# The keys' work moved from the first stage into the first FFN, and the recurrence shared between VectorE and GpSimd

**Trace summary.** One profiled execution on the slowest core, in us unless ns is written; L12 is line 12 of the kernel. 1 busy time (PEld: TensorE's weight loads), 2 busy tenths in 40 slices (PEclk: granted clock), 3 DMA queues, 4 the chain that ended last, 5 costly groups with the idle time before them and its releaser, 6 DMA issues. The chain is left out here.

```text
span 1081.0 us, 17338 instructions
## 1 busy us (share of the span) xinstructions
PE 865.8 (80%) x6353; PEld 536.8 (50%) x6353; DVE 649.7 (60%) x1383; ACT 523.8 (48%) x862; POOL 380.7 (35%) x335
## 2 busy tenths in 40 slices
PE   5875669997530777788888888778789899999997
PEld 3434436665310656656454455445445556555554
DVE  5967624446882677727435367765766666844444
ACT  3555524442210787715567844356346677433332
POOL 4977123332256355520214483200155324300000
PEclk9785589998765899989698999999899999999999
DMA  5022077781013677641203344211235453533332
GB/s 165 31 73 71 1 243 235 223 262 63 1 77 127 194 236 237 203 160 47 59 2 89 117 121 157 74 45 38 66 121 173 133 158 122 175 93 99 102 102 83
DMA packets 60430, 129.12 MB, mean 119 GB/s; under 512 B 9507, under 2 KB 25265, under 8 KB 60354
## 3 DMA queue, kind: packets, MB, share of 16 engines
q1 hardware_dynamic: 55746, 119.17, 35.6%
q0 software_dynamic: 4608, 8.94, 2.2%
HBM read 83.95 MB, written 48.27 MB: 122 GB/s over the span
## 5 line engine op out<-in xcount | busy, mean ns | idle before, releaser
L1463 PE MATMUL ps<-turned_buf,W 128*128 128x512 f16 x576 | 137.9, 391 | 8.3 <-POOL W L783 6.0
L2220 DVE SCALAR_TENSOR_TENSOR ctx_sb<-ps,ctx_sb 128x512 f32<-128x512 f32 x96 | 66.3, 691 | 128.6 <-PE ps L1463 87.6
L1463 PE MATMUL ps<-turned_buf,wb 128*128 128x512 f16 x576 | 135.3, 385 | 3.9 <-POOL wb L783 3.8
L780 POOL TENSOR_SCALAR W<-W 128x768 f32<-128x768 f32 x32 | 69.6, 2174 | 143.4 <-ACT wb L1063 73.9
L1051 ACT ACTIVATE ctxT<-ctx_sb 128x512 f16<-128x512 f32 x96 | 60.3, 628 | 118.7 <-DVE ctx_sb L2220 118.5
L2227 DVE TENSOR_TENSOR ctxT<-ctx_sb,ctxT 128x512 f16<-128x512 f32 x96 | 68.9, 718 | 64.1 <-ACT ctxT L1051 63.6
L1043 ACT ACTIVATE ctx_sb<-ps 128x512 f32<-128x512 f32 x96 | 57.2, 596 | 86.1 <-PE ps L1463 85.9
L1406 PE MATMUL ps<-turned_buf,W 128*128 128x512 f16 x360 | 90.4, 407 | 7.4 <-DVE W L2172 4.9
L1463 PEld LDWEIGHTS ps<-turned_buf,W 128*128 128x128 f16 x576 | 56.2, 101 | 74.4 <-issue 9.1
L1463 PEld LDWEIGHTS ps<-turned_buf,wb 128*128 128x128 f16 x576 | 55.9, 99 | 66.6 <-issue 5.5
L768 POOL DMA_INDIRECT slots<-arena x64 | 62.2, 972 | 59.9 <-ACT arena L1114 49.1
(11 more groups left out here) (396 smaller groups left out, 1751.9 us busy)
## 6 DMA issues: line engine op xcount, KB each, us to landing
W<-in_w SPq DMA_DIRECT2D x79, 384.0 KB, 3.8
arena<-seats SPq DMA_DIRECT2D x32, 288.0 KB
kept<-W SPq DMA_DIRECT2D x24, 384.0 KB, 4.2
kept<-wb SPq DMA_DIRECT2D x24, 384.0 KB, 4.2
W<-kept SPq DMA_DIRECT2D x24, 384.0 KB, 3.0
wb<-kept SPq DMA_DIRECT2D x24, 384.0 KB, 3.1
wb<-in_w SPq DMA_DIRECT2D x16, 384.0 KB, 4.0
seats<-k_norm SPq DMA_DIRECT2D x8, 720.0 KB, 5.4
```

The lines of the kernel that those rows point to most:

```text
L780: link(nc.gpsimd.tensor_scalar(W[:, n % 2, :], W[:, n % 2, :], WSCALE, None, ALU.mult))
L1463: last = nc.tensor.matmul(bank(4 + n), w4[k % 4][:, w, n * D + c * P:n * D + (c + 1) * P], x16[:, i, c, half * HALF:(half + 1) * HALF], st ...
L2220: nc.vector.scalar_tensor_tensor(h_g[:, g % 2, :], bank(5), 1.0 / WSCALE, h_s[:, g % 2, :], ALU.mult, ALU.mult).then_inc(sem("gated"), 1)
```

**Timings so far.**

- time, median of 3 runs: 1093.78 us (1085.85 to 1093.92)
- the profiled execution: time / span: 1082.81 us / 1081.0 us
- mean granted TensorE clock: 0.905
- PE busy: 865.8 us (80%)
- DVE busy: 649.7 us (60%)
- ACT busy: 523.8 us (48%)
- POOL busy: 380.7 us (35%)

**Task.**

```python
# layer 0: x += tanh(g) * wkv(layernorm(x), ctx); the recurrence, per feature, over the 128 steps
def step(carry, kv_t):
    aa, bb, pp = carry
    kt, vt = kv_t
    ww = u + kt
    q = jnp.maximum(pp, ww)
    e1 = jnp.exp(pp - q)
    e2 = jnp.exp(ww - q)
    y_t = (e1 * aa + e2 * vt) / (e1 * bb + e2)
    ww2 = pp + w
    q2 = jnp.maximum(ww2, kt)
    e1b = jnp.exp(ww2 - q2)
    e2b = jnp.exp(kt - q2)
    return (e1b * aa + e2b * vt, e1b * bb + e2b, q2), y_t
# layer 0 FFN: 8 experts of 176 hidden units, softmax router, top 2, and a shared expert of 352
# layer 2: keys and values of ctx by Wk, Wv; the keys are RMS-normalised per head (32 heads of 8)
# layer 2 FFN: two of the eight experts get low-rank additions (Ga Gb, Ua Ub, Da Db) to their weights
# layer 3: keys and values of ctx by wkv + bkv (16 heads of 16); wq and wp are rounded to int8 with
#          one scale per output channel
...
```

**Change tried.** DVE's recurrence loses the four clamping passes on each half (ACT now makes them as Relu of either sign, and one exponential over two of them), and POOL makes the numerator while DVE makes the denominator and the reciprocal. The norms, splits and turns of the keys leave the first stage: DVE and ACT do the norms and splits in pieces beside tiles 1 to 13 of layer 0's FFN, PE and ACT turn and copy them in three groups (6, 6 and 4) later, and the int8 rounding of wq and wp goes beside the same FFN. The low-rank additions are made on PE on top of the weight tile, in four buffers that are all loaded at once. The clearing of the DRAM rows comes early, in 12 pieces. The shared expert's tiles come first in layer 0's FFN, so that the router's weights are sent and read back from the fourth tile on. x is loaded in two halves, and the loops over the FFN's tiles are unrolled. The diff, cut to its core:

```diff
--- before.py
+++ after.py
...
 
 
 E0, F0, FS0 = 8, 176, 352
+SHARED0 = -(-FS0 // P)
 E1, F1 = 32, 128
 E2, F2 = 8, 256
 E3, F3 = 8, 512
-NT0 = -(-(E0 * F0 + FS0) // P)
+NT0 = E0 * F0 // P + SHARED0
...
         THIRD = dict(scores=4 * B, probs=4 * B, weighed=8 * B, oT=2 * B, o_turn=B, o_read=B, q_turn=B)
         SET_UP = dict(ident=1, mhalf=2, edges=7, idents=9, ones=10, earlier=12, v_ones=14, zeros=15)
-        KEYS_BEFORE = (2, 6)
-
-        K2_ORDER = (0, 4, 1, 5, 2, 6, 3, 7)
+        EXPS_AT = ((0, 0), (0, 1), (1, 0), (1, 1))
+        WKV_TURN_AT = (4, 6)
+        FOLD_AT = (1, 2, 3, 4, 5)
+        ZERO_PIECES = (8, 4)
+        ZERO_FIRST = 7
+        KEY_BANKS = (0, 1, 2, 3, 0, 1, 4, 5, 6, 7, 4, 5, 6, 7, 4, 6)
...
         @block.sync
         def _(sp):
-            sp.dma_start(x[:, :, :], a["x"].rearrange("b s d -> s b d")).then_inc(sem("x_in"), 16)
+            for h in range(2):
+                sl = slice(4 * h, 4 * h + 4)
+                sp.dma_start(x[:, sl, :], a["x"].rearrange("b s d -> s b d")[:, sl, :]).then_inc(sem("x_in", h), 16)
...
+            for e in range(LORA_E):
+                sp.dma_start(lora[e * LORA_R:(e + 1) * LORA_R, :, :], a["lora"][:, e]).then_inc(sem("lora_in"), 16)
             for k in range(LORA_T):
...
-                    sp.wait_ge(sem("folded_out"), 16 * k)
-                if k % (F2 // P) == 0:
-                    if k:
-                        sp.wait_ge(sem("fold_mm"), k)
-                    sp.dma_start(lora[:, :, :], a["lora"][:, k * P // F2]).then_inc(sem("lora_in"), 16)
-                sp.dma_start(fold, a["w2"][k]).then_inc(sem("fold_in"), 16)
-                sp.wait_ge(sem("fold_sum"), k + 1)
-                sp.dma_start(folded[k], fold).then_inc(sem("folded_out"), 16)
-            sp.wait_ge(sem("folded_out"), 16 * LORA_T)
+                sp.dma_start(fold[k], a["w2"][k]).then_inc(sem("fold_in", k), 16)
             sp.dma_start(wr[:, :, :], a["wr"]).then_inc(sem("late_in"), 16)
-            sp.wait_ge(sem("kv_mm"), 2 * B)
-            sp.dma_start(wq2[:, :, :], a["wq2"]).then_inc(sem("late_in"), 16)
             sp.dma_start(bq3[:, :], a["bq3"].partition_broadcast(P)).then_inc(sem("late_in"), 16)
             sp.dma_start(bp3[:, :], a["bp3"].partition_broadcast(P)).then_inc(sem("late_in"), 16)
             sp.dma_start(mask8[:, :, :].rearrange("p b s -> p (b s)"),
                          a["mask"].rearrange("b s -> (b s)").partition_broadcast(P)).then_inc(sem("late_in"), 16)
-
             sp.wait_ge(sem("set_up"), SET_UP["ones"])
...
                 sp.dma_start(W[:, slot, :], src).then_inc(sem("w_in", slot), 16)
 
-            def clear(i):
-
-                if i == 0:
-                    sp.wait_ge(sem("set_up"), SET_UP["zeros"])
-                no_rows = k_norm[:, 0:2, :, :].rearrange("p k b h -> p (k b h)")
-                for rows, wide in ((seats, ROW), (slots, D)):
+            def zero_pieces():
+
+                sp.wait_ge(sem("set_up"), SET_UP["zeros"])
+                for rows, wide, pieces in ((seats, ROW, ZERO_PIECES[0]), (slots, D, ZERO_PIECES[1])):
                     j = rows.shape[0] // P
-                    lo, hi = j * i // NT0, j * (i + 1) // NT0
-                    sp.dma_start(rows.rearrange("(j p) d -> p j d", p=P)[:, lo:hi, :],
-                                 no_rows[:, 0:wide].unsqueeze(1).to_broadcast((P, hi - lo, wide))).then_inc(sem("seats_zero"), 16)
+                    for i in range(pieces):
+                        lo, hi = j * i // pieces, j * (i + 1) // pieces
+                        sp.dma_start(rows.rearrange("(j p) d -> p j d", p=P)[:, lo:hi, :],
+                                     no_rows[:, 0:wide].unsqueeze(1).to_broadcast((P, hi - lo, wide))).then_inc(sem("seats_zero"), 16)
+                        yield
+
+            def fold_back(k):
+
+                sp.wait_ge(sem("fold_read"), 2 * (k + 1))
+                sp.dma_start(folded[k], fold[k]).then_inc(sem("folded_out"), 16)
+
+            def early():
+
+                zeros = zero_pieces()
+                for _ in range(ZERO_FIRST):
+                    next(zeros)
+                fold_back(0)
+                fold_back(1)
+                sp.wait_ge(sem("folded_out"), 16 * 2)
+                for i in range(2):
+                    sp.dma_start(W[:, i, :], a["w0"][i]).then_inc(sem("w_in", i), 16)
+                for _ in zeros:
+                    pass
+                sp.wait_ge(sem("kv_mm"), 2 * B)
+                sp.dma_start(wq2[:, :, :], a["wq2"]).then_inc(sem("wq2_in"), 16)
+                fold_back(2)
+                fold_back(3)
+                sp.wait_ge(sem("folded_out"), 16 * LORA_T)
+
+            def for_later():
+
+                sp.wait_ge(sem("wkv_y"), 2)
+                sp.dma_start(wq_f, a["wqp3"]).then_inc(sem("wqp_in"), 16)
 
             def loads_0():
-                sp.wait_ge(sem("wi"), 2)
 
                 for i in range(NT0):
                     if i >= 2:
                         w_load(a["w0"][i], i % 2, i - 1)
                         sp.wait_ge(sem("h_full"), 2 * i - 2)
+                    if i == SHARED0:
+                        routed_out()
                     for lo, hi, row in PIECES[i]:
                         sp.dma_start(wb[lo:hi, i % 2, :], routed[0][row].partition_broadcast(hi - lo))\
                             .then_inc(sem("wb_in", i % 2), 16)
...
-            routed_out()
+            early()
             loads_0()
...
+            def wkv(c, k):
+
+                pool.wait_ge(sem("wkv_exp"), 2 * c + k + 1)
                 pool.wait_ge(sem("ctxT_ready"), 4)
...
+                nc.gpsimd.tensor_tensor(wk_ev[c][:, k, :], wk_e[:, c, k + 1, :], v, ALU.mult).then_inc(sem("wkv_ev"), 1)
...
             inv_sqrt(0)
-            for b in range(B):
-                if b in KEYS_BEFORE:
-                    wkv(KEYS_BEFORE.index(b))
-                keys(b)
-                if b % 2:
-                    fold_lora(b // 2)
-            scale_diagonals()
-            refine_norms()
-            norm_k2(0)
-            for b in range(B // 2):
-                if b + 1 < B // 2:
-                    norm_k2(b + 1)
-                lo_k2(b)
+            def numerator(c):
+
+                num, e1 = wk_d[c][:, 1, :], wk_e[:, c, 3, :]
+                pool.wait_ge(sem("wkv_aa"), c + 1)
+                link(nc.gpsimd.tensor_tensor(num, e1, wk_aa[:, 0:LW], ALU.mult))
+                pool.wait_ge(sem("wkv_ev"), 2 * c + 2)
+                nc.gpsimd.tensor_tensor(num, num, wk_ev[c][:, 1, :], ALU.add).then_inc(sem("wkv_num"), 1)
+
+            for c, k in EXPS_AT:
+                wkv(c, k)
+                if k == 1:
+                    numerator(c)
             inv_sqrt(1)
             weigh_hidden()
...
+            def wkv_exp(c, k):
+
+                n = 2 * c + k + 1
+                act.wait_ge(sem("wkv_arg"), n)
+                for e, sign in ((2 * k, -1.0), (2 * k + 1, 1.0)):
+                    ins = nc.scalar.activation(wk_e[:, c, e, :], wk_d[c][:, k, :], ACT.Relu, scale=sign)
+                ins.then_inc(sem("wkv_relu"), 1)
+                act.wait_ge(sem("wkv_relu"), n)
+                nc.scalar.activation(wk_e[:, c, 2 * k:2 * k + 2, :], wk_e[:, c, 2 * k:2 * k + 2, :], ACT.Exp, scale=-1.0)\
+                    .then_inc(sem("wkv_exp"), 1)
...
             for b in range(B):
-                sl = b % 2
-                if b in KEYS_BEFORE:
-                    wkv_exp(KEYS_BEFORE.index(b))
                 act.wait_ge(sem("kv_mm"), 2 * b + 1)
-                if b >= 2:
-                    act.wait_ge(sem("k2_ms"), b - 1)
-                nc.scalar.activation(k_sq[:, sl, :], ps[:, 6, 0:D], ACT.Square).then_inc(sem("kv_out"), 1)
                 nc.scalar.activation(k_raw[:, b, :], ps[:, 6, 0:D], ACT.Copy).then_inc(sem("kv_out"), 1)
                 nc.scalar.activation(v2[:, b, :, 0:DH2], ps[:, 6, D:2 * D].rearrange("p (h d) -> p h d", d=DH2), ACT.Copy)\
                     .then_inc(sem("kv_out"), 1)
 
                 act.wait_ge(sem("kv_mm"), 2 * b + 2)
-                if b >= 1:
-                    act.wait_ge(sem("k3_turn"), b)
-                nc.scalar.activation(k3_raw[:, :], ps[:, 5, 0:D], ACT.Copy).then_inc(sem("kv_out"), 1)
-                for i in (0, 2):
-                    nc.scalar.activation(k3_st[:, :, i, :], ps[:, 5, 0:D].rearrange("p (h d) -> p h d", d=DH3), ACT.Copy)\
-                        .then_inc(sem("kv_out"), 1)
+                nc.scalar.activation(k3_of(b), ps[:, 5, 0:D], ACT.Copy).then_inc(sem("kv_out"), 1)
                 nc.scalar.activation(v3[:, b, :, 0:DH3], ps[:, 5, D:2 * D].rearrange("p (h d) -> p h d", d=DH3), ACT.Copy)\
                     .then_inc(sem("kv_out"), 1)
-                if b >= 1:
-                    k3_out(b - 1)
-                if b % 2:
-                    fold_copy(b // 2)
-            k3_out(B - 1)
-            k2_guess()
-
-            act.wait_ge(sem("wi_turn"), 1)
```

(288 more changed lines are left out.)

274 lines of the change are left out of this document (113 added, 161 removed).

**After the run.** New time over old: 0.959, so faster.

The changed kernel took 1045.03 us, median of four runs (1042.36 to 1051.52), against 1091.09 us for the kernel before, run beside it (1085.85 to 1093.92). The ratio is 0.959, 95% interval 0.953 to 0.965. The profiled execution took 1045.44 us with a span of 1043.6 us and a mean granted clock of 0.929. Over the span DVE rose from 649.7 to 672.7 us busy and GpSimd fell from 380.7 to 328.1 us.

The account below looks back on a forecast made before the run. Layer 0's FFN was taken to wait for x with the recurrence's output, normed again. From 1093.8 us, minus 47 (first stage) and 10 (FFN's start), plus 4 (keys' pieces) and 3 (turns), gave 1044 us, range 1027 to 1066.

Parts of the forecast that it names:

- the terms for the recurrence: DVE's first stage: start at about 14 us, 12 us for arguments of both halves, then 15 us per half; output at about 57.
- The first stage: Before layer 0's FFN: second norm of x starts near 72 us instead of 119.23, 47 us earlier.
- The output of the recurrence: DVE's first stage: the recurrence's output is there at about 57 us.
- the stretch from there to the second norm: Turning, adding, statistics and GpSimd's root take 12 us; GpSimd's products and PE's float32 key products may add some 3 us.
- the key products: Float32 key products on PE before the second norm; with GpSimd's products they may add some 3 us.
- The FFN's start: Layer 0's FFN: shared tiles first take GpSimd's 26.60 us wait for router weights off the path, estimated at 10 us.
- The keys' pieces beside the tiles: Layer 0's FFN: pieces nearly all fit in DVE's waits of some 2 us per half tile; 4 us charged over 13 tiles.
- The turns of the keys: Turns and copies of the keys fall beside DVE's norms and routing; 3 us charged.
- The other side: FFN tiles: pieces slow DVE and GpSimd, a tile takes over 12 us, ending at 1106; slower by over 1% given 0.03.

**Why the prediction was right: the time and the main step, with parts that missed in opposite directions.**

**Main cause.** The keys' norms and splits, the clamps, the int8 rounding and the waits behind them left the path in front of layer 0's FFN: the second norm of x started at 71.99 us instead of 119.23. The forecast of 1044 us (1027 to 1066) met 1045.03. That the place of the keys' work matters is shown by an experiment: with their pieces run on VectorE (DVE) ahead of the FFN again, the second norm started 25.1 us later and the time rose by 16.4 us to 1061.46 (ratio to the kernel before 0.973 instead of 0.959, which is 14.7 us). How the 47 us divide among the clamps, the rounding, the low-rank buffers and the keys is read from the timelines; none of the first three was undone alone.

**The close hit is in part luck.** The forecast counted 50 us down from 1093.8 us; measured beside each other, the two kernels differ by 46.1 us (1091.09 and 1045.03). Within the sum, parts missed by 5 to 7 us in opposite directions, as follows. Two of its figures do not add up: the terms for the recurrence (14, 12 and twice 15 us) give 56 us and not 57, and a tile of 12 us instead of 7.62 adds some 57 us over 13 tiles, which ends near 1100 us and not at 1106.

**The first stage, forecast 47 us, measured 47.24.** The total was right, its parts were not. The output of the recurrence was forecast at 57 us and came at 64.04; the stretch from there to the second norm was forecast at 12 us plus 3 for contention and took 7.95. The two misses of 7 us cancelled. What was under-priced is the contention of DVE and GpSimd: five passes of the two halves took 8.75 us more than they take alone (two scans 4.00 and 4.12 us instead of 2.31, a product 3.08 and two additions 2.93 instead of 1.23). In the changed kernel's timeline GpSimd starts a product of 2.02 us at 31.70, and DVE's pass of 1.23 us, started at 31.72, ends at 34.80; GpSimd's next product, started at 33.67, takes 3.00 us, and so on in turn:

```profile
31.70 2.02 POOL L694 TENSOR_TENSOR arena<-arena,ctxT 128x1032 f32<-128x1032 f32 x1 [4.73 <-ACT arena L878]
33.67 3.00 POOL L722 TENSOR_TENSOR arena<-arena 128x1032 f32<-128x1032 f32 x1
36.75 3.25 POOL L724 TENSOR_TENSOR arena<-arena 128x1032 f32<-128x1032 f32 x1
```

Each waits for what is left of the other's instruction. The Trainium skill, SBUF — State Buffer, section "SBUF: two separate sides", has it so: DVE and GpSimd share a port pair that is "an exclusive lock, not a bandwidth split", for a DVE operation with two SBUF inputs against a GpSimd one that reads SBUF. The trace agrees with this rule to within 0.15 us: the addition started at 34.84 lasts 2.93 us, and 1.23 us plus what was left of GpSimd's product (to 36.67) are 3.06; the scan of 4.00 us is one of 2.31 plus the 1.83 us that were left of a product that ended at 26.97. The reciprocal took 6.60 us in every case.

**The numerator on GpSimd gave almost nothing.** It spared DVE four passes of 1.23 us, 4.9 us. In exchange two additions took 2.93 us instead of 1.23, and a scan 4.12 instead of 2.30, 5.2 us in all, while with the numerator back on DVE one product took 2.53 us instead of 1.23. From the first linear scan to the output the sharing was worth 0.84 us (38.90 against 39.74), and with the numerator back on DVE the kernel took 1043.72 us against 1045.03, no difference. The gain of the recurrence is elsewhere: the clamps (10.3 us) and the rounding of wq and wp (5.8 us) are gone from DVE's first stage, and the waits of 8.02 and 1.84 us for exponentials and products.

**Missed: PE's own work behind the norm, 5 us.** The sum took the 47 us as the FFN's gain. The first gate/up product came only 42.2 us earlier, because PE still had the last batch row's float32 products and the last low-rank products to do (65.86 to 78.50 us) and turned x at 79.01, 7 us after its norm began. The forecast had named the key products, but only as a delay of the norm itself. The order of PE's work is behind this: it had stood idle for 5.95 us for the recurrence's output just before, with these products behind that output's turning. After that wait its granted clock was 0.50 (64 to 68 us), and the first four of the products took 3.62 us instead of 1.98. This also hid part of the keys' cost in the experiment: 25.1 us on DVE were 20.1 at the first product.

**The FFN's start, estimated 10 us, measured 10.2 by one trace of the kernel before and 7.7 by a second** (33.79 and 31.32 us from the first gate/up product to the third tile's gate read, 23.59 in the changed kernel). But the reason given, the 26.60 us wait of GpSimd for the router's weights, was only part of it. With the weights sent before the first tile the wait was back in full (26.08 us), and it cost 4.5 us, as PE had two tiles' gate/up products to do meanwhile. With the clearing of the rows put beside the tiles as well it cost 9.3 us (32.92 us, between the two traces of before), since the third tile's weights then landed 10.0 us after their issue and PE waited 5.14 us for them; in the two traces of the kernel before PE waited 4.92 and 3.21 us at the same place, in the first:

```profile
153.83 5.21 PE L1406 MATMUL ps<-turned_buf,W 128*128 128x512 f16 x12 [4.92 <-DVE W L2172]
```

The clearing beside the tiles alone cost 0.3 us there. So the order of the tiles and the early clearing did it together. Each of these costs comes from one trace; the times are 1047.16, 1049.88 and, with both, 1055.8 us against 1045.03, and only the last lies above every run of the changed kernel (1052.88 us and more against 1051.52 and less).

**The keys' pieces beside the tiles, charged 4 us, measured 4.3** (97.98 against 93.67 us from the second to the 14th tile, with and without them). The size was right, the account was not quite: the pieces fell into DVE's waits of about 2 us, but their passes with two inputs took up to 1.75 us instead of 0.69 beside GpSimd's work, and a tile took 8.17 us on DVE against the 7.80 that PE needs. PE lived on its lead at first, busy for 20.00 of 20 us in each stretch between 100 and 180 us, and then waited for DVE: it was busy for 17.56 us between 180 and 200.

**The turns of the keys, charged 3 us, cost nothing that shows.** From the FFN's first addition to layer 1's first scatter it takes 51.4 us in both kernels (252.74 to 304.12 and 204.72 to 256.14; 51.0 in the second trace of before): DVE's norms and routing go on while PE turns and ACT copies.

The sum by the first trace of before: 47.2 - 5.1 + 10.2 - 4.3 = 48.0 us at the FFN's end. The medians differ by 46.1 us, the two spans by only 37.4. A second trace of the unchanged kernel before shows most of why: its FFN ended 46.0 us after that of the changed kernel, its span was 1085.3 us instead of 1081.0, and layer 1's experts, which nothing in the change touches, took 114.9 us instead of 106.3; in the changed kernel and its variants they take 112.0 to 116.4. Why they vary was not tried. From the end of those experts to the end of the program it takes 612.6 and 611.0 us in the two traces of before, and 615.5 us in the changed kernel, 612.1 to 617.4 in its variants. Whether the change costs some us there is not shown.

**The other side** (a tile over 12 us) did not come: the tiles with the most pieces took 8 to 9.1 us.

**What to carry to other kernels.**

Work that only a later stage needs belongs beside a stage in which another engine is the limit, in pieces no longer than the gaps between its passes: 24 us of DVE passes cost 4.3 us there, and in front of it they held up the first product by 20.1. Before moving a pass from DVE to GpSimd beside other passes with two inputs in SBUF, add what each will wait for the other; here 4.9 us of passes spared were worth 0.84 us. A long wait on a helper engine (26 us) is not its price; look at what the limiting engine did meanwhile, and after shortening one engine's path ask what the others still have queued in front of the same point.

**What the runs showed of the hardware that was not expected.**

- The contention of DVE and GpSimd reaches the scans: a scan of 128x1032 in float32 took 2.31 us alone and 4.00 and 4.12 us when a GpSimd product was running at its start. The reciprocal, with one input, kept its 6.60 us, and GpSimd's product (started at 36.75 us, 3.25 us long) ended within it.
- After a wait PE can be slow for a while. With both the early weights and the late clearing PE waited 5.14 us; the next 12 products of 128x512 took 4.98 us instead of 2.75, at a mean granted clock of 0.54 (112.3 to 117.3 us), near the lower of its two levels (1.2 GHz). With the keys' work ahead of the FFN PE was idle for 19.76 us at a clock of 0.51, and the 16 turns of x then took 3.65 us at 0.50; in the changed kernel they took 1.94 us at 1.00. That second difference is not the price of the long wait: in the other four variants, without it, the same turns took 3.47 to 3.57 us.
